# Third stage of a two-layer decoder: attention scores as four products on quarters of TensorE's array, with q and k plain and q expanded in one pass

**Profiler page.** How to read it: one execution, slowest core, us unless ns; L and a number is a source line. 1 busy time by engine, 2 the same in 40 slices (tenths; PEclk the granted TensorE clock), 3 DMA queues, 4 the chain that set the end, 5 groups by cost and what they waited for, 6 DMA issues and landing times. The chain is left out here.

```text
span 949.9 us, 24421 instructions
## 1 busy us (share of the span) xinstructions
PE 798.1 (84%) x7661; PEld 543.9 (57%) x7662; DVE 672.5 (71%) x2208; ACT 410.5 (43%) x1072; POOL 363.3 (38%) x388
## 2 busy tenths in 40 slices
PE   6788898889888988886449999488999999999985
PEld 5555566556555655564326666355666666666663
DVE  1767777677777767766643333448999999999984
ACT  3344444443444344433213233146565656566651
POOL 1134342443344433434200000146756566666630
PEclk9899999999999999998769999779999999999975
DMA  5252111011101110100021111100111111111100
GB/s 185 100 203 83 28 32 36 21 33 33 33 19 30 33 33 19 30 22 12 20 64 52 46 48 44 40 22 25 29 44 30 40 30 39 30 39 33 29 19 20
DMA packets 53946, 41.09 MB, mean 43 GB/s; under 512 B 6784, under 2 KB 51840, under 8 KB 53120
## 3 DMA queue, kind: packets, MB, share of 16 engines
q1 hardware_dynamic: 50544, 28.24, 10.2%
q10 hardware_dynamic: 1296, 7.91, 2.4%
q0 software_dynamic: 2048, 4.20, 1.4%
HBM read 28.26 MB, written 12.06 MB: 42 GB/s over the span
## 5 line engine op out<-in xcount | busy, mean ns | idle before, releaser
L174 ACT ACTIVATE n_log<-n_var 128x2 f32<-128x2 f32 (+2 forms) x74 | 15.1, 204 | 239.4 <-DVE n_var L197 239.4
L550 POOL TENSOR_TENSOR e<-e,row_max 128x1024 f32<-128x1024 f32 x32 | 60.7, 1897 | 138.8 <-DVE row_max L655 138.8
L1211 POOL TENSOR_TENSOR q_heads<-xq_t,head_scaled 128x512 f32<-128x512 f32 x64 | 66.9, 1066 | 82.8 <-ACT xq_t L1169 82.8
L1018 PEld LDWEIGHTS ps_c<-e_c,v_heads_c 64*64 64x64 f32 x2048 | 69.4, 140 | 29.1 <-issue 22.4
L1018 PE MATMUL ps_c<-e_c,v_heads_c 64*64 64x64 f32 x2048 | 82.4, 229 | 0.9 <-DVE v_heads_c L1264 0.9
L1218 POOL DMA_INDIRECT y_in<-mid_y,idx x32 | 31.3, 979 | 135.1 <-DVE idx L1232 130.2
L1040 PE MATMUL ps_c<-q_heads,xk_t 128*128 128x512 f32 x128 | 74.4, 669 | 2.1 <-POOL q_heads L1211 1.6
L363 PE MATMUL ps<-x_t,wqk 128*128 128x128 f32 x512 | 68.6, 290 | 6.3 <-DVE n_sum L647 5.5
L533 POOL TENSOR_TENSOR k_heads<-k_t,weights 128x1024 f32<-128x1024 f32 x32 | 60.5, 1891 | 17.8 <-ACT k_t L511 17.8
L363 PEld LDWEIGHTS ps<-x_t,wqk 128*128 128x128 f32 x512 | 62.8, 200 | 7.5 <-issue 5.9
L201 DVE SCALAR_TENSOR_TENSOR n_half<-n_guess 128x2 f32<-128x2 f32 (+2 forms) x74 | 51.9, 702 | 21.3 <-ACT n_guess L176 21.3
(11 more groups left out here) (202 smaller groups left out, 2043.4 us busy)
## 6 DMA issues: line engine op xcount, KB each, us to landing
ctx_t<-in_ctx_t SPq DMA_DIRECT2D x32, 128.0 KB, 2.3
w<-in_w ACTq DMA_DIRECT2D x2, 2048.0 KB, 8.1
mid_x<-x SPq DMA_DIRECT2D x64, 64.0 KB, 1.6
xs<-mid_sorted SPq DMA_DIRECT2D x40, 64.0 KB, 1.8
mid_y<-y SPq DMA_DIRECT2D x40, 64.0 KB, 1.6
x_t<-in_x_t SPq DMA_DIRECT2D x32, 64.0 KB, 1.8
x_nat<-in_x SPq DMA_DIRECT2D x32, 64.0 KB, 2.0
b<-in_b ACTq DMA_DIRECT2D x1, 2048.0 KB, 8.3
```

Of the source, the lines that this page charges most:

```text
L550: pool.tensor_tensor(e[t.m % 2][:, :, :], e[t.m % 2][:, :, :], spread(row_max[t.m % 2][:, :], 2, S), ALU.subtract).then_inc(sub_ready, 1)
L1018: mm = pe.matmul(mix_ps[b][half * S:(half + 1) * S, :], v_heads[rows, half, h * HALF * HD:(h + 1) * HALF * HD], e[t.m][rows, half * HALF + ...
L1211: pool.tensor_tensor(q_heads[:, r, :, :], spread(xq_t[:, r, :], 1, HALF), spread(head_scaled[:, :], 2, S), ALU.mult).then_inc(qexp_ready, 1)
```

**Timings so far.**

| | before |
|---|---|
| time, median of 3 (lowest to highest) | 953.71 us (952.39 to 957.67) |
| span of the profiled execution, first to last instruction | 949.9 us |
| granted TensorE clock, whole span, and from 700 to 900 us | 0.928, and 1.00 |
| busy, whole span: TensorE, VectorE, ScalarE, GpSimd | 798.1, 672.5, 410.5, 363.3 us |
| busy, 700 to 900 us (third stage): TensorE, VectorE, ScalarE, GpSimd | 190.2, 188.3, 123.7, 125.9 us |
| one turn of the steady third stage | 9.32 us |
| L1040, the two score products of a turn, from first start to last end | 1.12 and 1.13 us |
| L1290, shortest, median, longest | 0.341, 0.909, 1.003 us |
| TensorE idle before L1053 (transposes), 700 to 900 us, until VectorE's x | 9.1 us in 21 turns |

**Task.**

```python
def _L1_xattn_ref(KV, Q, Wq, bq, Wk, bk, Wo, bo):     # H = 16 heads, HD = 8
    q = (Q @ Wq + bq).reshape(b, q_len, H, HD)
    k = (KV @ Wk + bk).reshape(b, kv_len, H, HD)
    v = k
    scores = jnp.einsum('bqhd,bkhd->bhqk', q, k) / jnp.sqrt(jnp.float32(HD))
    attn = jax.nn.softmax(scores, axis=-2)
    ctx = jnp.einsum('bhqk,bkhd->bqhd', attn, v).reshape(b, q_len, D)
    return ctx @ Wo + bo
...
x = _layernorm(x + _L0_attn_ref(x, ...))
x = _layernorm(x + _L0_xattn_ref(ctx_1024, x, mask, ...))
x = _layernorm(x + _L0_ffn_ref(x, ...))
x = _layernorm(x + _L1_attn_ref(x, ...))
x = _layernorm(x + _L1_xattn_ref(ctx_1024, x, ...))
x = _layernorm(x + _L1_ffn_ref(x, ...))
```

**Change tried.** k and q of the cross attention are projected with one product each, over all 128 columns, and evicted with one operation each, without blocks and zeros. q is expanded by one GpSimd pass over 128x1024 elements in place of two over 128x512. The scores are four products, one for each half of the heads and each sequence, that use 64 rows and 64 columns of the array each. They stand behind both parts of the mixing product and the L1061 product, and ahead of the transposes; L1061 stood behind the transposes. k's product goes to another PSUM bank.

```diff
         sim = new("sim_c", [P, P])
-        xk_t = new("xk_t", [P, 2, P])
+        xk_t = new("xk_t", [P, P])
         xk = [new(f"xk{m}", [P, D]) for m in range(2)]
-        xq_t = new("xq_t", [P, 2, S])
-        q_heads = new("q_heads", [P, 2, HALF, S])
+        xq_t = new("xq_t", [P, P])
+        q_heads = new("q_heads", [P, HALF, P])
         e = [new(f"e_c{m}", [P, XH, S]) for m in range(UNROLL)]
         row_max = [new(f"row_max_c{m}", [P, XH]) for m in range(2)]
         rden = new("rden_c", [P, XH])
...
         k_ps, q_ps = (ps[:, 0, k * P:(k + 1) * P] for k in range(2))
         xq_ps = ps[:, 6, 2 * P:3 * P]
-        xq_ps = xq_ps.rearrange("p (r n) -> p r n", r=2)
         v_ps, xk_ps, lg_ps = ps[:, 1, 0:D], ps[:, 1, D:2 * D], ps[:, 1, 2 * D:2 * D + E1]
         st_ps = z_ps = ps[:, 2, 0:P]
         ffn_ps, wo_ps = ps[:, 2, P:2 * P], ps[:, 2, 2 * P:3 * P]
-        xkt_ps, hid_ps = ps[:, 7, P:2 * P].rearrange("p (r n) -> p r n", r=2), ps[0:M1, 6, P:2 * P]
+        xkt_ps, hid_ps = ps[:, 0, 2 * P:3 * P], ps[0:M1, 6, P:2 * P]
         s_ps = ps[:, 4:6, :]
         turned_ps = ps[:, 7, 2 * P:3 * P], ps[:, 3, 0:P], ps[:, 3, P:2 * P]
         mix_ps = ps[:, 3, 2 * P:2 * P + S], ps[:, 7, 0:S]
...
-                for r in range(2):
-                    if t := j.tile(7):
-                        if r == 1 and not j.tile(4):
-                            wait(pe, xkt_ready, before(j, 3))
-                        mix(t, r, range(0 if r else EARLY, HALF)).then_inc(mix_done, 1)
-                    if t := j.tile(4):
-                        pe.wait_ge(qexp_ready, 2 * t.n + r + 1)
-                        if r == 0:
-                            pe.wait_ge(xkt_ready, t.n + 1)
-                            wait(pe, s_read, t.n)
-                        mm = pe.matmul(s_ps[:, r, :], xk_t[:, r, :], q_heads[:, r, :, :].rearrange("p h n -> p (h n)"),
-                                       start=True, stop=True)
-                        if r == 1:
-                            mm.then_inc(s_done, 1)
-                wait(pe, turned_ready, turned_before(j))
                 if t := j.tile(7):
-                    pe.wait_ge(mix_ready, 2 * t.n + 2)
-                if not j.tile(4):
-                    wait(pe, xkt_ready, before(j, 3))
-                for k, (lag, ready, src) in enumerate(turned):
-                    if t := j.tile(lag):
-                        pe.wait_ge(ready, t.n + 1)
-                        pe.transpose(turned_ps[k], src[t.m % len(src)][:, :], w("ident")).then_inc(turned_done, 1)
+                    mix(t, 0, range(EARLY, HALF)).then_inc(mix_done, 1)
+                    mix(t, 1).then_inc(mix_done, 1)
+                if t := j.tile(4):
+                    pe.wait_ge(xkt_ready, t.n + 1)
+                    wait(pe, s_read, t.n)
+                    pe.wait_ge(qexp_ready, t.n + 1)
                 if isinstance(j.n, int):
                     wait(pe, xk_ready, before(j, 5))
                     wait(pe, v_ready, before(j, 2))
                 wait(pe, top_ready, before(j, 8))
                 if t := j.tile(5):
                     mm_rows = pe.matmul(xk_ps, ctx_t[t.m][:, :], w("x1_wk"), start=True, stop=True)
+                if t := j.tile(4):
+                    for b in range(PER):
+                        for r in range(2):
+                            rows, own = slice(r * S, (r + 1) * S), slice(b * S, (b + 1) * S)
+                            mm = pe.matmul(s_ps[own, r, :], xk_t[rows, own], q_heads[rows, :, own], start=True, stop=True)
+                    mm.then_inc(s_done, 1)
+                wait(pe, turned_ready, turned_before(j))
+                if t := j.tile(7):
+                    pe.wait_ge(mix_ready, 2 * t.n + 2)
+                for k, (lag, ready, src) in enumerate(turned):
+                    if t := j.tile(lag):
+                        pe.wait_ge(ready, t.n + 1)
+                        pe.transpose(turned_ps[k], src[t.m % len(src)][:, :], w("ident")).then_inc(turned_done, 1)
+                if not j.tile(4):
+                    wait(pe, xkt_ready, before(j, 3))
                 if t := j.tile(2):
                     pe.wait_ge(turned_ready, turned_before(j) + 1)
                     wait(pe, kq_ready, t.n)
...
                     wait(pe, hid_relu, before(j, 8))
                 wait(pe, xq_ready, before(j, 3))
                 if t := j.tile(3):
-                    for r in range(2):
-                        for b in range(PER):
-                            mm_side = pe.matmul(xq_ps[b * S:(b + 1) * S, r, :], w("x1_wq")[:, r * S:(r + 1) * S],
-                                           turned_t[:, P + b * S:P + (b + 1) * S], start=True, stop=True)
+                    mm_side = pe.matmul(xq_ps, w("x1_wq"), turned_t[:, P:2 * P], start=True, stop=True)
                 if t := j.tile(8):
                     mm_side = pe.matmul(hid_ps, w("shared_w1"), turned_t[:, 2 * P:3 * P], start=True, stop=True)
                 if j.tile(3) or j.tile(8):
...
                 if t := j.tile(3):
                     wait(pe, xkt_ready, t.n)
                     pe.wait_ge(ctx_loaded[t.m], 16 * (t.q + 1))
-                    for r in range(2):
-                        for b in range(PER):
-                            if (t6 := j.tile(6)) and r == b == 1:
-                                pe.wait_ge(vexp_ready, t6.n + 1)
-                                pe.wait_ge(e_ready, t6.n + 1)
-                            mm = pe.matmul(xkt_ps[b * S:(b + 1) * S, r, :], w("x1_wk")[:, r * S:(r + 1) * S],
-                                           ctx_t[t.m][:, b * S:(b + 1) * S], start=True, stop=True)
-                    mm.then_inc(xkt_done, 1)
+                    if t6 := j.tile(6):
+                        pe.wait_ge(vexp_ready, t6.n + 1)
+                        pe.wait_ge(e_ready, t6.n + 1)
+                    pe.matmul(xkt_ps, w("x1_wk"), ctx_t[t.m][:, :], start=True, stop=True).then_inc(xkt_done, 1)
                 if t := j.tile(6):
                     if not j.tile(3):
...
                     act.activation(hid[:, :], hid_ps, ACT.Relu).then_inc(hid_relu, 1)
                 if t := j.tile(3):
                     act.wait_ge(side_done, turns(j, 3))
-                    wait(act, qexp_ready, 2 * t.n)
-                    for r in range(2):
-                        last = act.activation(xq_t[:, r, :], xq_ps[:, r, :], ACT.Identity, bias=w("x1_bq")[:, r:r + 1])
-                    last.then_inc(xq_ready, 1)
+                    wait(act, qexp_ready, t.n)
+                    act.activation(xq_t[:, :], xq_ps, ACT.Identity, bias=w("x1_bq")).then_inc(xq_ready, 1)
                 if t := j.tile(8):
                     act.wait_ge(hid_relu, t.n + 1)
                     wait(act, sums_done, turns(j, 2) - 1)
...
                 if t := j.tile(3):
                     act.wait_ge(xkt_done, t.n + 1)
                     wait(act, s_done, t.n)
-                    for r in range(2):
-                        for b in range(PER):
-                            own = slice(b * S, (b + 1) * S)
-                            last = act.activation(xk_t[own, r, own], xkt_ps[own, r, :], ACT.Identity,
-                                                  bias=w("x1_bk")[own, r:r + 1])
-                    last.then_inc(xkt_ready, 1)
+                    act.activation(xk_t[:, :], xkt_ps, ACT.Identity, bias=w("x1_bk")).then_inc(xkt_ready, 1)
                 lanes = [k for k, lag in enumerate((1, 2, 7, 8)) if j.tile(lag)]
                 if lanes:
                     norm_scalar(act, norm, j.n, lanes[0], lanes[-1] + 1)
...
                 if t := j.tile(3):
                     pool.wait_ge(xq_ready, t.n + 1)
                     wait(pool, s_done, t.n)
-                    for r in range(2):
-                        pool.tensor_tensor(q_heads[:, r, :, :], spread(xq_t[:, r, :], 1, HALF),
-                                           spread(head_scaled[:, :], 2, S), ALU.mult).then_inc(qexp_ready, 1)
+                    pool.tensor_tensor(q_heads[:, :, :], spread(xq_t[:, :], 1, HALF), spread(head_scaled[:, :], 2, P),
+                                       ALU.mult).then_inc(qexp_ready, 1)
                 if t := j.tile(5):
                     pool.wait_ge(max_ready, t.n + 1)
                     pool.tensor_tensor(e[t.m][:, :, :], e[t.m][:, :, :], spread(row_max[t.m % 2][:, :], 2, S),
...
             dve.tensor_copy(bv_wide[:, :], w("a1_bv").broadcast_to([P, P]))
             dve.tensor_scalar(head_scaled[:, :], w("head_of_row"), HD ** -0.5, None, ALU.mult).then_inc(const_ready, 1)
             dve.memset(v_heads[:, :, :], 0.0)
-            dve.memset(xk_t[:, :, :], 0.0)
             dve.memset(norm.idle[:, :], 0.0)
             dve.wait_ge(fused, 1)
             dve.tensor_copy(wvo[:, :], ps[:, 0, 0:D])
```

(7 more changed lines are left out.)

**Predicted.** It took the third stage's 9.32 us loop through VectorE, TensorE, ScalarE and GpSimd as the bound; -0.21, -0.13, -0.2 and +0.41 us made -0.13 us a turn, 3 us plus 4 us from fill and drain, giving 947 us, range 935 to 957.

**Outcome.** Run time went up by 2.4%.

The kernel after takes 976.39 us (median, 972.79 to 981.53) against 954.28 us for the kernel before (952.39 to 957.67): a ratio of 1.0242, 95% interval 1.020 to 1.0283. It is slower by 22 us.

The account below looks back on a forecast made before the run.

Parts of the forecast that it names:

- TensorE's saved work: Score products before the transposes: eight quarter passes 1.09 us against 2.25 us, counted as nothing since TensorE waits there anyway.
- the rival case of 959 us: Third stage: q_heads starts no earlier, so +0.41 -0.2 us remain in 24 turns, 5 us; slower overall had 0.15.
- The start of the q_heads pass: GpSimd's q expansion, third stage: starts 0.34 us earlier, -0.21 us from moving L1061 and -0.13 us from evicting xq_t once.
- the moved product: L1061 on TensorE leaves the place between transposes and projections: -0.21 us a turn.
- the single eviction of xq_t: ScalarE evicts xq_t once in the third stage: -0.13 us a turn.
- The single pass: q_heads on GpSimd: 1.89 us for 2.09, -0.2 us, but VectorE's L1290 waits for all of it, +0.41 us.
- The sum of the steady turn: Third-stage loop: all terms together -0.13 us a turn, 3 us over 24 full turns.
- The 4 us forecast for the turns that fill and drain the stage: Third stage's start and end: 16 turns gain an estimated 0.25 us each, 4 us.

**Why the prediction was wrong.**

The main cause: with 0.7 to 0.8 us less work a turn (TensorE was busy 8.91 us in a turn of the kernel before and 8.23 us in a full-clock turn of the kernel after) TensorE idled up to 2.0 us in one piece before the transposes, its granted clock fell from 1.00 (2.4 GHz) to 0.50 (1.2 GHz) in part of the turns, and at that clock TensorE itself became the limit of the turn. 9 steady turns of the kernel after at full clock took 9.33 us, the other 16 took 10.75 us, where the kernel before has 9.36 us; 16 times 1.39 is 22 us, of the 24.1 us between the profiled executions, and the medians differ by 22 us. Two runs show it from either side. The kernel after with its score products issued twice (called the filler below), 0.86 us of useless work a turn and nothing else changed, kept the full clock and took 954.78 us for 976.39 (ratio to before 1.0013, interval 0.9985 to 1.0042). The kernel before with half of its score columns left out in the steady turns lost the clock in turns of 11.14 and 11.36 us and became slower, 965.04 us (1.0124, interval 1.0068 to 1.0179). The Trainium skill, in TensorE: Matmul & The Clock Gate, section What's actually happening, has it that "the default state is throttled, and activity releases the throttle"; these traces agree, with 0.50 after an idle 1.58 us and 1.00 in every steady turn once the filler was there. The Trainium skill, in TensorE: Matmul & The Clock Gate, section HAM oscillation — how this bites in real kernels, tells of an engine that waits in each iteration of a loop and starts again at the low clock; here the wait is for VectorE and not for a DMA, and 16 of 25 turns show a low clock.

How the low clock reaches the end of the turn is seen in the trace of the kernel after. TensorE's waits in front of the transposes were slack at 2.4 GHz. At 1.2 GHz the mixing product takes 2.46 us for its 48 passes instead of 1.44, and VectorE, which in the kernel before was busy for 188 of the 200 us from 700 to 900 us, waits for TensorE:

```profile
757.71 1.44 PE L1017 MATMUL ps_c<-e_c,v_heads_c 64*64 64x64 f32 x48
...
769.44 2.46 PE L1017 MATMUL ps_c<-e_c,v_heads_c 64*64 64x64 f32 x48
```

```profile
778.75 0.29 DVE L1254 TENSOR_TENSOR sim_c<-ps_c,weights 128x128 f32<-128x128 f32 x1 [2.45 <-PE ps_c L1090]
```

The steps of the prediction, one by one:

- TensorE's saved work was counted as nothing, because TensorE waits there anyway. This is the step that failed. The saved time did stand off the path, but the idle time that it left cost the clock. Every duration of the sum was taken at full clock, and neither the sum nor the rival case of 959 us asked whether the clock would stay. The saving itself was put too high: the prediction set 1.09 us for the eight quarter passes against 2.25 us for the two score products, where the kernel before in the new order shows 1.88 us for both back to back, so 0.79 us, and TensorE's busy time of a turn fell by 0.68 us (8.91 to 8.23).
- The start of the q_heads pass was to come 0.34 us earlier, by the moved product and the single eviction of xq_t. Right: with the clock kept by the filler, it starts 3.85 us after VectorE's x (757.02 to 760.87), where before it was 4.22 us (763.54 to 767.76), 0.37 us earlier. xq_t is evicted in 0.36 us for 0.50, and this eviction starts 3.42 us after x for 3.64, where 0.21 us had been forecast for the moved product. VectorE's x with the filler, and in the kernel before:

```profile
757.02 0.96 DVE L206 TENSOR_SCALAR x<-n_sum,n_moments,n_rstd 128x128 f32<-128x128 f32 x3
```

```profile
763.54 0.95 DVE L206 TENSOR_SCALAR x<-n_sum,n_moments,n_rstd 128x128 f32<-128x128 f32 x3
```

- The single pass was to hold VectorE's sum of y and x until its end. Right: the sum ends 0.14 us after the pass and takes 1.51 to 1.59 us, for 0.77 to 0.91 with two passes and 0.34 without any. From the start of q_heads to the end of the variance add it is 4.23 us for 3.97; +0.21 us had been forecast and +0.26 came. The Trainium skill, in SBUF — State Buffer, section SBUF: two separate sides, calls the pair of ports that VectorE and GpSimd share an exclusive lock, held for the whole instruction by whoever comes first; the trace agrees, in that a sum of 0.34 us stretches until 0.14 us after the pass.
- The sum of the steady turn, forecast at -0.13 us, came to -0.06 us with the filler at full clock (232.51 us for 234.02 in 25 turns). The 4 us forecast for the turns that fill and drain the stage had no row behind them and did not come: in the profiled run with the filler these turns took 2.2 us more than in the kernel before, 1.8 us of it in draining, where three turns had clocks of 0.63 to 0.80. With the filler the change thus gave nothing measurable (ratio 1.0013), and not 7 us.
- Making q_heads in two passes again, with the filler in place, gave 948.43 us, 6.35 us less than with the single pass and 0.35% less than the kernel before (ratio 0.9965, interval 0.9939 to 0.999). The single pass, not the products, took back what the earlier start had given. That this time lies near the forecast of 947 us is luck: it is another kernel, with the filler and without the single pass.

The new order of TensorE's products is no cause: the kernel before in that order, with the same work, took 952.58 us (0.9983, interval 0.9955 to 1.0011) at full clock in its steady turns.

What stays open: how much idle time the clock tolerates was not settled. The waits averaged 0.80 us with the filler, where it held, and 1.15 us in the kernel before with half of its score columns, where it fell. In the kernel after each of ten waits from 1.58 to 2.05 us was followed by a low clock and none of nine from 0.69 to 1.54 us; with half of the score columns left out, waits of 1.23 and 1.24 us were followed by one in three turns of eight, so the length of this one wait alone does not decide. The runs changed TensorE's work and its idle time together and do not tell the two apart. The kernel after with two passes and without filler was not tried.

**What to carry to other kernels.**

Before work is taken from a TensorE that waits for others, look at the idle time that it leaves in each iteration and at the granted clock of that stretch: a saving off the critical path can cost the clock and so move the critical path onto TensorE. Where the clock falls, a few useless products ahead of the wait tell within one run whether that is the cause; here they gave back 21.6 us. And one long GpSimd pass is not better than two short ones where VectorE has an instruction to slip in between: 0.19 us of GpSimd time saved cost 0.23 us a turn.

**What the runs showed of the hardware.**

- TensorE lost its full clock although it had been busy for 8.23 us of the 9.35 us of the turn just before. Within two microseconds after an idle 1.58 us it ran at 1.2 GHz, and it did so for 13.6 us while it was busy without a break. The longest such wait in the kernel after is 2.0 us.
- Products on quarters of the array also help to keep the clock up: the filler was made of 64x64 products alone, and with it all 25 steady turns were at 1.00.
- Eight passes of 64x64 with 512 columns took 1.09 us and sixteen 1.95 us, while four full-array passes of 512 columns took 1.88 us. That is 0.43 us for four more quarter passes (0.86 us for eight) and 0.47 us for one full-array pass: four quarters run side by side at the price of one full-array pass.
